# Half of the blocks of P transposed by DMA, and the product with x one pair later, in a causal attention and Strassen feed-forward kernel

**Profiler page.** The page is one execution under the profiler, slowest core; times in us unless marked ns, Lnnn a source line. Parts: engine busy times, 40 slices in busy tenths (PEclk is TensorE's granted clock), DMA queues, the critical chain, the costliest instruction groups (busy, mean ns, idle before and its releaser), DMA issues.

```text
span 2854.1 us, 38177 instructions; the slowest of 8 cores (2847.6 to 2854.1 us)
## 1 busy us (share of the span) xinstructions
PE 2824.0 (99%) x13600; PEld 1300.4 (46%) x13600; DVE 1419.5 (50%) x2119; ACT 683.0 (24%) x1055; POOL 226.2 (8%) x432
## 2 busy tenths in 40 slices
PE   8999999999999999999999999999999999999998
PEld 3444444454444444444444444444444444444443
DVE  2333343457884444464444425885444464444414
ACT  2333333363331111111111203331111111111101
POOL 1000000100000000000000010000000000000000
PEclk9999999999999999999999999999999999999999
DMA  9330334764445555555555576445555555555554
GB/s 194 61 60 9 51 60 74 118 184 96 83 81 84 89 89 88 85 86 86 86 88 89 94 134 136 83 81 88 87 86 87 89 85 85 89 86 86 88 118 111
DMA packets 82278, 260.68 MB, mean 91 GB/s; under 512 B 18224, under 2 KB 18608, under 8 KB 81840
## 3 DMA queue, kind: packets, MB, share of 16 engines
q0 software_dynamic: 61632, 223.37, 46.9%
q1 hardware_dynamic: 17728, 26.23, 3.0%
q10 hardware_dynamic: 2736, 8.65, 1.0%
HBM read 466.88 MB, written 12.58 MB: 168 GB/s over the span
## 4 chain that ended last, share of the span: by engine, by line
PE 97%; DMA 2%; DVE 0%; issue 0%; ACT 0%; SPq 0%; DVEq 0%; POOLq 0%; ACTq 0%
PE ps L673 52%; PE ps L597 9%; PE ps L437 8%; PE ps L409 8%; PE ps L563 7%; PE ps L615 6%; PE ps L513 2%; PE ps L684 2%; PE pst L422 1%; PE ps L485 1%; DMA wb<-w3t 1%; DMA wkf<-wk 1%; PE ps L475 1%; DMA wb<-h1t 0%; PE pst L458 0%
## 5 line engine op out<-in xcount | busy, mean ns | idle before, releaser
L725 DVE TENSOR_TENSOR wadd<-wb 128x1536 bf16<-128x1536 bf16 x248 | 237.2, 957 | 704.7 <-PE ps L673 650.4
L673 PE MATMUL ps<-hid,wadd 128*128 128x512 bf16 x1984 | 509.1, 379 | 0.8 <-DVE wsub L726 0.8
L673 PE MATMUL ps<-fadd,wsub 128*128 128x512 bf16 x1984 | 468.7, 379 | 0.0
L673 PE MATMUL ps<-fsub,wb 128*128 128x512 bf16 x1984 | 468.7, 379 | 0.0
L673 PEld LDWEIGHTS ps<-hid,wadd 128*128 128x128 bf16 x1984 | 194.0, 98 | 235.1 <-issue 1.2
L673 PEld LDWEIGHTS ps<-fadd,wsub 128*128 128x128 bf16 x1984 | 194.1, 98 | 234.1
L673 PEld LDWEIGHTS ps<-fsub,wb 128*128 128x128 bf16 x1984 | 194.1, 98 | 234.1
L1127 ACT COPY tmp<-ps 128x512 f32<-128x512 f32 x62 | 36.3, 585 | 1009.8 <-PE ps L673 1009.8
L597 PE MATMUL ps<-x1fm,wb 128*128 128x512 bf16 x1152 | 253.5, 379 | 1.6 <-DVE y L901 1.6
L673 PE MATMUL ps<-fadd,wadd 128*128 128x512 bf16 x992 | 254.6, 379 | 0.0
L437 PE MATMUL ps<-rxk,ptb 128*128 128x512 bf16 x1088 | 246.6, 379 | 2.8 <-DVE oacc L880 2.8
(11 more groups left out here) (122 smaller groups left out, 2409.3 us busy)
## 6 DMA issues: line engine op xcount, KB each, us to landing
wb<-h1t POOLq DMA_DIRECT2D x128, 512.0 KB, 5.1
wb<-h2t POOLq DMA_DIRECT2D x128, 512.0 KB, 5.1
wb<-wblk POOLq DMA_DIRECT2D x64, 512.0 KB, 5.1
rxt<-xkt POOLq DMA_DIRECT2D x32, 512.0 KB, 13.1
rxk<-xk POOLq DMA_DIRECT2D x32, 512.0 KB, 13.5
wb<-w3t POOLq DMA_DIRECT2D x24, 512.0 KB, 5.5
xqt<-xqtok ACTq DMA_DIRECT2D x16, 512.0 KB, 3.5
out<-z SPq DMA_DIRECT2D x16, 512.0 KB, 2.7
```

Of the source, the lines that this page charges most:

```text
L673: x = e.matmul(ps[:, (n % 8) * 512:(n % 8 + 1) * 512], wf[:, wi, k, :], af[:, ai, 4 * q + k, :], start=(q == 0 and k == 0), stop=(q == 3 a ...
L725: e.tensor_add(out=self.wadd[hp % 2][:], in0=raw[:, 0:3], in1=raw[:, 1:4]).then_inc(s["wsum"], 1)
```

**Starting point.**

- time, median of 3 runs: 2880.25 us (2857.93 to 3253.33)
- the profiled execution's own time: 2855.6 us
- its span, slowest core (all cores): 2854.1 us (2847.6 to 2854.1)
- TensorE busy (matmul): 2824.0 us, 99%
- VectorE, ScalarE, GpSimd busy: 1419.5, 683.0, 226.2 us
- chain that ended last: TensorE 97%, DMA 2%
- mean busy share of the DMA engines, 150 to 300, 300 to 450, 450 to 600 us: 0.27, 0.33, 0.64
- granted TensorE clock, all cores: 0.999

**Computes.**

```python
kv = x @ W.T
K, V = kv[..., :d], kv[..., d:]
scores = einsum('bqd,bkd->bqk', x, K) + causal_mask
x = layernorm(x + (x + softmax(scores) @ V))
h = silu(x @ w1.T * s1) * (x @ w2.T * s2)
h = gelu(h @ h1.T * t1)
h = gelu(h @ h2.T * t2)
x = layernorm(x + (x + h @ w3.T * s3))
```

**Patch.** For pairs 4 to 65 half of the key blocks of P (4 of 8, or 2 of 4) are transposed by DMAs on SyncE's queue, from `psb` straight into `ptb`; TensorE transposes the other half and ScalarE copies only that. `psb` and `ptb` get four buffers each (three and two before), and the product with x runs three pairs behind the scores where it ran two behind.

```diff
+BLOCKS = [4 * h for h in HALVES]
+BY_DMA = [n // 2 if p >= 4 and PAIRS[p][0] < 6 else 0 for p, n in enumerate(BLOCKS)]
+NPB = 4
+LAG = 3
+PT_DMAS = [sum(BY_DMA[x] for x in range(p % NPB, p + 1, NPB)) for p in range(NPAIR)]
...
     def sync_program(self, e):
...
+        for p in range(NPAIR):
+            if not BY_DMA[p]:
+                continue
+            e.wait_ge(s["expd"], p + 1)
+            if p >= NPB:
+                e.wait_ge(s["o_mm"], p - NPB + 1)
+            for q in range(BLOCKS[p] - BY_DMA[p], BLOCKS[p]):
+                e.dma_start(out=self.ptb[p % NPB][:, q * 128:(q + 1) * 128],
+                            in_=self.psb[p % NPB][:, q * 128:(q + 1) * 128],
+                            transpose=True).then_inc(s[f"pt_dma{p % NPB}"], 16)
...
     def transposes(self, e, p):
-        for q in range(4 * HALVES[p]):
+        for q in range(BLOCKS[p] - BY_DMA[p]):
...
     def values(self, e, p):
         for oh in range(2):
             for k in range(nk):
-                i = e.matmul(ps[:, (4 + oh) * 512:(5 + oh) * 512], self.ptb[p % 2][:, k * 128:(k + 1) * 128],
+                if oh == 0 and k == nk - BY_DMA[p]:
+                    e.wait_ge(s[f"pt_dma{p % NPB}"], 16 * PT_DMAS[p])
+                i = e.matmul(ps[:, (4 + oh) * 512:(5 + oh) * 512], self.ptb[p % NPB][:, k * 128:(k + 1) * 128],
...
     def tensor_program(self, e):
-        for k in range(NPAIR + 2):
+        for k in range(NPAIR + LAG):
             if k < NPAIR:
                 self.scores(e, k)
             if 1 <= k <= NPAIR:
                 self.transposes(e, k - 1)
...
-            if k >= 2:
-                self.values(e, k - 2)
+            if k >= LAG:
+                self.values(e, k - LAG)
...
     def scalar_program(self, e):
-                w = 512 * HALVES[p]
+                w = 128 * (BLOCKS[p] - BY_DMA[p])
                 e.wait_ge(s["t_mm"], p + 1)
-                if p >= 2:
-                    e.wait_ge(s["o_mm"], p - 1)
-                e.copy(out=self.ptb[p % 2][:, 0:w], in_=self.pst[2 + p % 2][:, 0:w]).then_inc(s["pt_ev"], 1)
+                if p >= NPB:
+                    e.wait_ge(s["o_mm"], p - NPB + 1)
+                e.copy(out=self.ptb[p % NPB][:, 0:w], in_=self.pst[2 + p % 2][:, 0:w]).then_inc(s["pt_ev"], 1)
...
-                if k >= 3:
-                    e.wait_ge(s["t_mm"], k - 2)
-                e.activation(out=self.psb[k % 3][:, 0:w], in_=ps[:, b0 * 512:b0 * 512 + w], func=Act.Exp,
+                if k >= NPB:
+                    e.wait_ge(s["t_mm"], k - NPB + 1)
+                    if BY_DMA[k - NPB]:
+                        e.wait_ge(s[f"pt_dma{k % NPB}"], 16 * PT_DMAS[k - NPB])
+                e.activation(out=self.psb[k % NPB][:, 0:w], in_=ps[:, b0 * 512:b0 * 512 + w], func=Act.Exp,
```

More of the change, by code:

```diff
@@ L223, in __init__ @@
         self.z = at("z", RQ_O, [128, 8, 1024], F32)
-        self.psb = [at(f"psb{i}", C_O + 2 * i * KB1, [128, 1024], BF16) for i in range(3)]
-        self.ptb = [at(f"ptb{i}", C_O + (6 + 2 * i) * KB1, [128, 1024], BF16) for i in range(2)]
+        self.psb = [at(f"psb{i}", (C_O + 2 * i * KB1) if i < 3 else SUM_O, [128, 1024], BF16) for i in range(NPB)]
+        self.ptb = [at(f"ptb{i}", (C_O + 6 * KB1 if i < 2 else SUM_O - 2 * KB1) + 2 * i * KB1, [128, 1024], BF16)
+                    for i in range(NPB)]
         self.dm = at("dm", C_O + 10 * KB1, [128, 512], BF16)
@@ L245, in __init__ @@
             "small eps first0 first1 first2 first3 first4 first5 first6 first7 first_v first_a cast_id ld0 ld1 ld2 ld3 ld4 ld5 ld6 ld7 q_mm q_ev_a q_ev_v "
-            "s_mm t_mm o_mm rmax negm alpha expd pt_ev acc lsum linv norm "
+            "s_mm t_mm o_mm rmax negm alpha expd pt_ev pt_dma0 pt_dma1 pt_dma2 pt_dma3 acc lsum linv norm "
             "xq_ld0 xq_ld1 f_t f_pt f_mm f_y f_bn f_mv f_lnv f_rstd f_nb f_x1 xt_mm xt_ev rows_st late x1_ld "
@@ L420, in transposes @@
             e.wait_ge(s["pt_ev"], p - 1)
-        for q in range(4 * HALVES[p]):
+        for q in range(BLOCKS[p] - BY_DMA[p]):
             i = e.transpose(self.pst[2 + p % 2][:, q * 128:(q + 1) * 128],
-                            self.psb[p % 3][:, q * 128:(q + 1) * 128], self.idb[:])
+                            self.psb[p % NPB][:, q * 128:(q + 1) * 128], self.idb[:])
         i.then_inc(s["t_mm"], 1)
@@ L493, in tensor_program @@
                 self.transposes(e, k - 1)
-            if k == NPAIR + 1:
+            if k == NPAIR + LAG - 1:
                 e.wait_ge(s["pt_ev"], NPAIR - 1)
                 self.px_transposes(e, 0)
-            if k >= 2:
-                self.values(e, k - 2)
+            if k >= LAG:
+                self.values(e, k - LAG)
         e.wait_ge(s["pt_ev"], NPAIR)
@@ L868, in vector_program @@
                                     scalar2=None, op0=Alu.min).then_inc(s["negm"], 1)
-            if k >= 2:
-                p = k - 2
+            if k >= LAG:
+                p = k - LAG
                 j, m = PAIRS[p]
@@ L1032, in scalar_program @@
                        in_=ps[:, i * 512:(i + 1) * 512].rearrange("p (a f) -> p a f", a=4)).then_inc(s["q_ev_a"], 1)
-        for k in range(NPAIR + 3):
+        for k in range(NPAIR + LAG + 1):
             if 1 <= k <= NPAIR:
                 p = k - 1
-                w = 512 * HALVES[p]
+                w = 128 * (BLOCKS[p] - BY_DMA[p])
                 e.wait_ge(s["t_mm"], p + 1)
-                if p >= 2:
-                    e.wait_ge(s["o_mm"], p - 1)
-                e.copy(out=self.ptb[p % 2][:, 0:w], in_=self.pst[2 + p % 2][:, 0:w]).then_inc(s["pt_ev"], 1)
+                if p >= NPB:
+                    e.wait_ge(s["o_mm"], p - NPB + 1)
+                e.copy(out=self.ptb[p % NPB][:, 0:w], in_=self.pst[2 + p % 2][:, 0:w]).then_inc(s["pt_ev"], 1)
             if k < NPAIR:
@@ L1047, in scalar_program @@
                                  scale=-1.0, bias=self.col(NEGM_C + k)).then_inc(s["alpha"], 1)
-                if k >= 3:
-                    e.wait_ge(s["t_mm"], k - 2)
-                e.activation(out=self.psb[k % 3][:, 0:w], in_=ps[:, b0 * 512:b0 * 512 + w], func=Act.Exp,
+                if k >= NPB:
[3 more added lines that the diff above has]
+                e.activation(out=self.psb[k % NPB][:, 0:w], in_=ps[:, b0 * 512:b0 * 512 + w], func=Act.Exp,
                              bias=self.col(NEGM_C + k), accum_out=self.col(RS_C + k)).then_inc(s["expd"], 1)
-            if k == NPAIR:
+            if k == NPAIR + LAG - 2:
                 self.load_rows(e, 0)
                 self.load_rows(e, 1)
-            if k == NPAIR + 1:
+            if k == NPAIR + LAG - 1:
                 self.px_copy(e, 0)
-            if k >= 3 and DIAG[k - 3]:
-                self.normalise(e, PAIRS[k - 3][1])
+            if k > LAG and DIAG[k - LAG - 1]:
+                self.normalise(e, PAIRS[k - LAG - 1][1])
         e.wait_ge(s["eps"], 2)
```

**Outcome.** About level: a run takes 0.46% less time than it did.

| | before | after |
|---|---|---|
| time, median of 18 runs each | 2869.4 us | 2848.24 us |
| lowest run | 2855.41 us | 2844.51 us |
| ratio of the times, 95% interval | | 0.9954 (0.9937 to 0.997) |
| span of the profiled execution, slowest core | 2854.1 us | 2843.3 us (2836.3 to 2843.3 over the cores) |
| first matmul of the scores to first product with Wv, by core | 507.4 to 507.6 us | 496.3 to 498.8 us |

The kernel is faster by 0.46%: 13 us of 2857, and 9 to 18 us by the interval. The slowest core's span is 10.8 us shorter, and the loop with its end 9 to 11 us by core. In some runs the cores of one die have a lower granted clock and the time is up to 21% longer; the medians of this table hold such runs, while the ratio and the times of the experiments leave them out.

What follows compares the result with a forecast made beforehand. TensorE was taken to bound the loop over the pairs: 13 us off for 238 transposes, less 3 us for late landings, makes 10 us off the fastest run's 2857.93 us, so 2848 us, range 2836 to 2888 us.

Steps and rivals of the forecast that it cites:

- The price of a transpose: TensorE's loop over the pairs: eight transposes cost 0.44 us, 0.055 us each; 238 moved to DMAs take 13 us off.
- The copies on ScalarE: Copies of transposed blocks on ScalarE: the smaller copies are off the path.
- SyncE's queue: Four DMA transposes take 4.9 to 6.1 us of a 7.14 us step; the queue should keep up, without much to spare.
- The way to the other side: SyncE's issues take 2.1 us each, the queue sets the step, about 2920 us; slower by over 2% had chance 0.17.
- The 3 us taken off: Gain reduced by 3 us because TensorE waits for landings that grow towards 21.4 us while a key group is loaded.
- the later product gives nothing by itself: Product with x three pairs behind the scores: no gain of its own, since TensorE bounds the loop.
- The slack: Exponential to product's first DMA block: 19.3 us; four issues and a landing need about 11.3 us, so 8 us left.

**Why the prediction was right.**

The forecast was 2848 us, 10 us less than the 2857.93 us of the fastest run then known. The ratio of the times, 0.9954, is 13 us less, with an interval of 9 to 18 us, and the slowest core's span is 10.8 us shorter. That the median, 2848.24 us, lies within 1 us of the forecast is luck: the lowest time is 2844.51 us. The main cause is the one that was argued: 238 transposes that TensorE no longer does, at the 0.055 us that one adds to a busy TensorE. With those put back on TensorE and everything else of the change left in, the loop over the pairs took 509.5 us against 496.3 us, on cores where TensorE waited for no DMA. That is 13.2 us more, for 238 x 0.055 = 13.1 us.

- *The price of a transpose.* Each has a record of 219 ns, and eight have 0.61 us of busy time; the forecast took the distance from the first of the eight to the start of what follows them, 0.44 us. That is a quarter of the record for each, and right: by the records the change would have been worth 52 us. The Trainium skill, page "TensorE: Matmul & The Clock Gate", Part 1, gives 55.6 ns between the starts of two matmuls of 128 columns at the full clock; the trace agrees, with 0.44 us for eight, 55 ns each.
- *The copies on ScalarE.* Held to be off the path. They were: ScalarE lost 23.6 us of busy time and the loop gained nothing by it. With small copies and with whole ones it took the same 509.5 us when TensorE did all transposes.
- *SyncE's queue.* Forecast to keep up, at 1.21 to 1.53 us an issue, from transposes out of DRAM elsewhere in the same kernel. It took 1.20 us at the median, and after its first wait the queue still waited 53 times for an exponential. The way to the other side, issues of 2.1 us, did not come. What it would look like was shown with 7 of 8 blocks on the queue: 2968.2 us, with issues 1.33 us apart and the queue setting the time.
- *The 3 us taken off.* The size was about right, and its ground only partly, so this is luck in part. They were put down to late landings while keys are loaded. Those cost 0 to 1.9 us by core; 2.0 us went to a thing that the forecast left out, a third product that waits for VectorE's accumulator as the loop drains. The forecast had said that the later product gives nothing by itself; with the later product and the four buffers alone, without DMAs, it costs 2.0 us (loop 509.5 us for 507.4 to 507.6 before). On a core without a late landing the sum closes: 13.1 less 2.0 is 11.1 us, and the loop went from 507.6 to 496.3 us on core 5, 11.3 us.
- *The slack.* The forecast had 8 us between a pair's last landing and its use, with landings of 5.2 us; they took 2.7 us at the median, and the slack was enough but for the 0 to 1.9 us of waits. What the later product is for was not priced: with the product two steps behind the scores and the same DMAs, TensorE waited 17 to 25 us for them and the kernel took 1.0072 of the time before. By the forecast's own sum the median landing would have fitted in two steps; the late ones, up to 13.5 us there, did not. The Trainium skill, page "DMA: Bandwidth & Descriptors", section "Rules for kernel authors", says to issue a DMA early and wait for it late; the two kernels agree, with 0 to 1.9 us of waits by core for the later product and 17 to 25 for the earlier.

**What to carry to other kernels.**

Where TensorE is the chain, read the price of a small instruction from the starts of its neighbours and not from its record: here 55 ns against 219. Work handed to a DMA queue came off the end here only while the queue's issues fitted in a step, and while the steps between issue and use covered the late landings and not the median one alone. The deeper pipeline cost one more draining step, 2.0 us, so it must earn that. With issues of 1.2 us and a step of 7.1 us, half of the blocks fitted and seven eighths did not.

**What was not expected of the hardware.**

After a wait of 5.53 us TensorE ran on slowly. In the kernel with the product two pairs behind the scores, the 12 matmuls behind that wait took 4.33 us; after the change the 12 behind a wait of 1.84 us took 2.75:

```profile
215.79 2.75 PE L460 MATMUL ps<-rxk,ptb 128*128 128x512 bf16 x12 [1.84 <-DMA ptb<-psb]
```

The granted clock shows it. These are windows on core 5 with the product two pairs behind; their last three columns are granted clock, DMA share and GB/s:

```profile
195.50:199.60 4.10, 4.10 (x12) 1.53 (x13) 0.00 (x0) 0.00 (x0) 0.00 (x0) 0.61 0.08 16
199.70:203.10 3.40, 3.40 (x17) 1.54 (x16) 1.23 (x1) 0.00 (x0) 2.11 (x4) 1.00 0.24 20
...
400.00:500.00 100.00, 96.41 (x470) 44.41 (x471) 37.73 (x56) 28.31 (x56) 4.22 (x8) 0.97 0.35 62
```

and this one is on core 6 with 7 of 8 blocks by DMA:

```profile
500.00:600.00 100.00, 76.90 (x334) 33.56 (x335) 29.40 (x45) 19.15 (x45) 5.54 (x11) 0.88 0.52 89
```

Behind the 5.53 us wait the clock was 0.61, so most of that stretch ran at the lower of the two levels, 1.2 GHz; in the next it was back at 1.00. Behind the wait of 1.84 us it was 1.00, as it was after the change (core 1) in all windows of 100 us from 100 to 700 us. The Trainium skill, page "TensorE: Matmul & The Clock Gate", Part 1, says that TensorE's clock is held at half rate by default and activity releases it; the 0.61 behind the wait and the 1.00 after it agree.

On core 5 the loop with the product two pairs behind is 32.6 us longer than after the change (528.9 against 496.3). Of these, 23.9 us are waits for the DMAs, and the shorter drain gives 2.0 back. The 10.7 us that are left are the lower clock: over the loop TensorE is busy 10.65 us longer with as many instructions, at 0.98 against 1.00. The two loops, first with the product two pairs behind, then after the change, with TensorE's busy time behind the length of the window:

```profile
75.00:603.90 528.90, 502.17 (x2515) 233.81 (x2516) 195.28 (x270) 154.38 (x288) 29.01 (x55) 0.98 0.44 78
71.10:567.40 496.30, 491.52 (x2515) 232.36 (x2516) 195.43 (x270) 154.51 (x288) 29.52 (x56) 1.00 0.48 83
```
